# A cross-network tower on one core: the batch's last 64 rows split into a first and a last step of 32 rows

## What was changed

There are 33 steps instead of 32. The last 64 rows of the batch are divided: their first 8 places of each 16 make a new step 0 of 32 rows, 512 columns and 8 gathers, the others a last step 32 of the same size; steps 1 to 31 are the full steps of before. Tiles, evictions and DMAs of the two small steps are half as wide. The first units are written out by hand: (0,0), then both units of (1,0), then (2,0,0), layer 0 of step 1, (2,0,1), and then (1,1). Layer 2 of step 0 also takes its input by `select_hidden`, and all of its tiles are multiplied by VectorE. Step 0 belongs to the last block, so its sums over the dimensions are kept in places of their own until the end (`add_last_halves`; `xsum` and `x3_sum` have one more part). In the steady order, ScalarE orders and squares step s+3 in unit (2,s,1), where it did so in (2,s,0). `top_y` lies in the space of `w0_mirror`.

```diff
...
-STEPS = BATCH // STEP_B
-STEPS_PER_BLOCK = STEPS // BLOCKS
+STEPS = BATCH // STEP_B + 1
+STEPS_PER_BLOCK = BLOCK // STEP_B
...
+def places(s):
+    return ROWS_LO // 2 if s in (0, STEPS - 1) else ROWS_LO
+def first_place(s):
+    return ROWS_LO // 2 if s == STEPS - 1 else 0
+def run(s):
+    return DLOW * places(s)
+def half_columns(s):
+    return ROWS_HI * run(s)
+def part(s):
+    return (s + 1) % STEPS_PER_BLOCK
+def block_of(s):
+    return (s - 1) // STEPS_PER_BLOCK if s > 0 else BLOCKS - 1
+GATHER_ORDER = [(s, i) for s in range(STEPS) for i in range(places(s))]
...
-    order = [(0, 0), (0, 1), (1, 0)]
-    for t in range(STEPS):
+    order = [(0, 0), (1, 0), (0, 1), (2, 0), (0, 2), (1, 1)]
+    for t in range(1, STEPS):
...
-UNITS = [(layer, s, g) for layer, s in GROUPS for g in range(1 if layer == 0 else HALVES)]
-UNITS.insert(3, UNITS.pop(1))
-SELECTED = 5
+UNITS = [(0, 0, 0), (1, 0, 0), (1, 0, 1), (2, 0, 0), (0, 1, 0), (2, 0, 1), (1, 1, 0), (1, 1, 1), (0, 2, 0)]
+SPLIT = 7
+UNITS += [(layer, s, g) for layer, s in GROUPS[6:] for g in range(1 if layer == 0 else HALVES)]
+SELECTED = 7
...
+    if (layer, s) == (2, 0):
+        return [0]
+    return [t % 2, 2] if layer == 0 else [1 - t % 2]
...
-    if layer == 0 or (layer, s) == (1, 0) or (layer, s, g) == (1, 1, 0):
+    if layer == 0 or s == 0 or (layer, s, g) == (1, 1, 0):
...
-PIECES[2:4] = [(UNITS[2], 0, 2), PIECES[3], (UNITS[2], 2, 4)]
+PIECES[SPLIT:SPLIT + 2] = [(UNITS[SPLIT], 0, 2), PIECES[SPLIT + 1], (UNITS[SPLIT], 2, 4)]
...
-            sp.dma_start(idx[:, 0, :], ids[:, 0:GATHERS]).then_inc(idx_in, 16)
+            sp.dma_start(idx[:, 0:places(0)], ids[:, 0:places(0)]).then_inc(idx_in, 16)
...
+            def add_last_halves(layer, s):
+                pool.wait_ge(evacuated, GROUP[layer, s] + 1)
+                rows = [[STEPS_PER_BLOCK * BANK, P], [run(s), ROWS_HI], [places(s), DLOW // 2], [1, places(s)]]
+                out = xsum[layer][:, 1, (s != STEPS - 2) * ROWS_HI:(s != STEPS - 2) * ROWS_HI + ROWS_HI, :]
+                nc.gpsimd.tensor_tensor(out=out.rearrange("p q (d b) -> p q d b", b=ROWS_LO)[:, :, :, first_place(s):
+                                                                                          first_place(s) + places(s)],
+                                        in0=bass.AP(xs[layer], part(s) * BANK, rows),
+                                        in1=bass.AP(xs[layer], part(s) * BANK + run(s) // 2, rows), op=ALU.add
+                                        ).then_inc(last_summed[layer], 1)
+            def add_block(layer, c):
+                if c < BLOCKS - 1:
+                    add_halves(layer, c)
+                else:
+                    add_last_halves(layer, STEPS - 2)
+                    add_last_halves(layer, STEPS - 1)
...
-            for s in range(FIRST_STEPS):
-                for i in range(GATHERS):
-                    gather(s, i)
-            n = FIRST_STEPS * GATHERS
-            while n < FIRST_STEPS * GATHERS + EARLY:
-                gather(n // GATHERS, n % GATHERS)
+            n = 0
+            while GATHER_ORDER[n][0] < FIRST_STEPS:
+                gather(n)
+                n += 1
+            for layer in range(2):
+                add_last_halves(layer, 0)
+            for _ in range(EARLY):
+                gather(n)
                 n += 1
...
-                if (layer, s, g) == (1, 1, 1):
-                    add_halves(0, 0)
-                if (layer, g) == (2, 1) and s % 2 == 1 and s + 1 < STEPS:
-                    add_halves(0, (s + 1) // 2)
-                if (layer, g) == (2, 0) and s % 2 == 0:
-                    add_halves(1, s // 2)
+                if (layer, s, g) == (1, 2, 1):
+                    add_block(0, 0)
+                if (layer, g) == (2, 1) and s % 2 == 0 and s + 2 < STEPS:
+                    add_block(0, s // 2)
+                if (layer, g) == (2, 0) and s % 2 == 1:
+                    add_block(1, s // 2)
...
+                columns = [[1, STEP]] if half_columns(s) == BANK else [[BANK, DHIGH], [1, half_columns(s)]]
+                nc.vector.tensor_tensor(out=by_halves(zv[:, n % RING, 0:tiles, 0:2 * half_columns(s)], s),
+                                        in0=bass.AP(x_ps[slot(unit)], 0, [[STEP, P], [0, tiles], *columns]),
+                                        in1=by_halves(rot[s % SETS][:, first:first + tiles, 0:2 * half_columns(s)], s), op=ALU.mult
...
+                if (layer, s, g) == (1, 0, 1):
+                    evacuate(1, 0)
                     squares(1)
                 if (layer, s) == (0, 1):
                     evacuate(0, 1)
+                    load_x_rep(1, 1, 1)
+                if (layer, s, g) == (2, 0, 1):
                     order(2)
-                    load_x_rep(1, 1, 1)
+                    write_scratch(2, [1])
+                    evacuate(2, 0)
+                    squares(2)
+                if (layer, s) == (0, 2):
+                    evacuate(0, 2)
+                    load_x_rep(1, 2, 0)
+                    load_x_rep(1, 2, 1)
                 if SELECTED <= n + 1 < len(UNITS):
                     fill(n + 1)
-                if g == 0 and n > UNIT[0, 1, 0]:
+                if g == 0 and n > UNIT[0, 2, 0]:
                     evacuate(*GROUPS[GROUP[layer, s] - 1])
-                if layer == 2 and g == 0 and s + 2 < STEPS:
+                if layer == 2 and g == 0 and 0 < s < STEPS - 2:
                     load_x_rep(1, s + 2, 0)
                     load_x_rep(1, s + 2, 1)
-                if (layer, s, g) == (1, 1, 0):
-                    squares(2)
-                if layer == 2 and g == 0 and s + 3 < STEPS:
+                if layer == 2 and g == 1 and 0 < s < STEPS - 3:
                     order(s + 3)
                     squares(s + 3)
 
-                if layer == 1 and s > 0:
+                if layer == 1 and s > 1:
                     load_x_rep(2, s - 1, g)
+                if (layer, s, g) == (1, 2, 0):
+                    order(3)
+                    squares(3)
                 if (layer, s) == (2, STEPS - 2):
                     load_x_rep(2, STEPS - 1, g)
...
+                columns = half_columns(key[1])
+                width = columns // len(banks(*key))
                 for n, bank in enumerate(banks(*key)):
                     for ab in range(2):
                         ins = nc.tensor.matmul(acc[bank][HID * ab:HID * ab + HID, 0:width], weights,
-                                               z[:, ab * BANK + n * width:ab * BANK + (n + 1) * width],
+                                               z[:, ab * columns + n * width:ab * columns + (n + 1) * width],
...
-                    select_hidden(0, 0)
-                    select_hidden(0, 1)
-                if (layer, s, g) == (1, 0, 1):
-                    if first == 0:
-                        select_fields(1)
-                    else:
-                        select_hidden(1, 0)
+                    select_hidden(1, 0, 0)
+                    select_hidden(1, 0, 1)
+                if (layer, s, g) == (2, 0, 0):
+                    select_hidden(2, 0, 0)
+                    select_fields(1)
+                if (layer, s) == (0, 1):
+                    select_hidden(2, 0, 1)
+                if (layer, s, g) == (2, 0, 1):
+                    select_hidden(1, 1, 0)
...
-    by_step = plain("ids").reshape(STEPS, PAIRS, 2, ROWS_LO, FIELDS)
-    arrays["ids"] = np.ascontiguousarray(by_step.transpose(1, 4, 2, 0, 3).reshape(P, STEPS * GATHERS))
+    ids = plain("ids").reshape(-1, ROWS_HI, ROWS_LO, FIELDS)
+    by_step = [ids[-1][:, :ROWS_LO // 2], *ids[:-1], ids[-1][:, ROWS_LO // 2:]]
+    arrays["ids"] = np.ascontiguousarray(np.concatenate(
+        [rows.reshape(PAIRS, 2, -1, FIELDS).transpose(0, 3, 1, 2).reshape(P, -1) for rows in by_step], axis=1))
...
```

More of the change, by code:

```diff
@@ L82, in slot @@
 def slot(unit):
-    return unit % 2 if unit < 4 else (unit + 1) % 2
+    return unit % 2 if unit < SPLIT + 2 else (unit + 1) % 2
 def slot_before(unit):
@@ L157, in small_work @@
 def small_work():
-    work = {(2, 2 * c, 1): ("fold01", c) for c in range(BLOCKS)}
+    work = {(2, 2 * c + 1, 1): ("fold01", c) for c in range(BLOCKS)}
     for q in range(BLOCKS // 2 - 1):
-        t = 4 * q + 4
+        t = 4 * q + 5
         places = [(2, t, 0), (1, t + 2, 0), (2, t + 1, 0), (1, t + 3, 0), (1, t + 4, 0), (2, t + 3, 0), (1, t + 5, 0)]
@@ L229, in build @@
         xs = [sb(f"x{n + 1}_sb", [P, STEPS_PER_BLOCK, BANK]) for n in range(3)]
-        xsum = [sb(f"x{n + 1}_sum", [P, STEPS_PER_BLOCK * ROWS_HI, RUN // 2]) for n in range(2)]
-        x3_sum = sb("x3_sum", [P, 2, STEPS_PER_BLOCK, STEP_B])
+        xsum = [sb(f"x{n + 1}_sum", [P, 2, STEPS_PER_BLOCK * ROWS_HI, RUN // 2]) for n in range(2)]
+        x3_sum = sb("x3_sum", [P, 3, STEPS_PER_BLOCK, STEP_B])
         zv = sb("zv", [P, RING, 2, STEP])
@@ L263, in build @@
         summed = [sem(f"x{n + 1}_summed") for n in range(3)]
```

(94 more changed lines are left out.)

66 lines of the change are left out of this document (33 added, 33 removed).

## The computation

```python
# e: (2048, 32, 16), gathered from 32 embedding tables by ids (2048, 32)
e = jnp.stack([tbl_0[ids[:, 0]], ..., tbl_31[ids[:, 31]]], axis=1)
x0, xk, outs = e, e, []
for W in (W0, W1, W2):             # W0 (32, 32, 64), W1 and W2 (32, 64, 64)
    xk = relu(einsum('bmd,bhd,mhk->bkd', x0, xk, W))
    outs.append(sum(xk, axis=2))
h = concatenate(outs + [dense_ctx], axis=1)      # (2048, 208)
h = relu(h @ W_top1 + b_top1)                    # 512
h = relu(h @ W_top2 + b_top2)                    # 256
y = h @ W_top3                                   # (2048, 1)
```

## Where the time went without the edit

| | us |
|---|---|
| median of 3 runs | 1162.87 (1162.7 to 1163.0) |
| profiled execution, its own time | 1163.36 |
| its span | 1161.6 |

### One profiled run, no edit

The page is one execution under the profiler, slowest core; times in us unless marked ns, Lnnn a source line. Parts: engine busy times, 40 slices in busy tenths (PEclk is TensorE's granted clock), DMA queues, the critical chain, the costliest instruction groups (busy, mean ns, idle before and its releaser), DMA issues.

```text
span 1161.6 us, 17395 instructions
## 1 busy us (share of the span) xinstructions
PE 1112.3 (96%) x6796; PEld 495.4 (43%) x6796; DVE 1097.6 (94%) x566; ACT 322.4 (28%) x525; POOL 944.7 (81%) x676
## 2 busy tenths in 40 slices
PE   1799999999999999999999999999999999999998
PEld 0333333334444443444444444444444444444556
DVE  0699999999999999999999999999999999999995
ACT  1022322232223232232223332322233232323222
POOL 7778888888888888888888888888888888885530
PEclk9999999999999999999999999999999999999999
DMA  3677567666556677556767755776765676766330
GB/s 107 233 254 243 170 196 234 229 229 219 159 199 219 226 228 248 166 174 209 243 213 244 218 174 181 224 234 218 247 197 165 192 239 220 237 211 197 124 73 1
DMA packets 117281, 232.12 MB, mean 200 GB/s; under 512 B 22304, under 2 KB 48048, under 8 KB 117200
## 3 DMA queue, kind: packets, MB, share of 16 engines
q1 hardware_dynamic: 64144, 160.97, 39.7%
q10 hardware_dynamic: 36672, 65.82, 19.5%
q0 software_dynamic: 16384, 4.23, 3.2%
HBM read 157.00 MB, written 8.40 MB: 142 GB/s over the span
## 4 chain that ended last, share of the span: by engine, by line
PE 78%; POOL 9%; DVE 5%; issue 3%; DMA 2%; SPq 1%; ACT 0%; ACTq 0%; POOLq 0%; DVEq 0%
PE acc L695 71%; DVE zv L462 5%; POOL zp L404 5%; POOL emb L390 4%; PE top_ps L823 2%; DMA rot<-x_rows 2%; PE acc L744 1%; PE top_ps L810 1%; PE top_ps L813 1%; SPq L334 1%; PE top_ps L768 1%; SPq L315 0%; DMA x_rows<-x0t 0%; PE top_ps L831 0%; POOL x_sum L415 0%
## 5 line engine op out<-in xcount | busy, mean ns | idle before, releaser
L462 DVE TENSOR_TENSOR zv<-x_ps,rot 128x2048 f32<-128x2048 f32 (+1 forms) x524 | 1077.9, 2132 | 35.7 <-DMA rot<-x_rows 20.9
L695 PE MATMUL acc<-zv,w_sb 128*64 128x512 f32 x3380 | 766.0, 593 | 4.6 <-DVE zv L462 3.8
L390 POOL DMA_INDIRECT emb<-tables,idx x512 | 488.2, 953 | 141.0 <-issue 131.3
L695 PEld LDWEIGHTS acc<-zv,w_sb 128*64 128x64 f32 x3380 | 275.8, 137 | 404.7 <-issue 335.4
L404 POOL TENSOR_TENSOR zp<-rot,x_rep 128x1024 f32<-128x1024 f32 x125 | 416.1, 3329 | 36.3 <-DMA x_rep<-x_sb 19.9
L528 ACT ACTIVATE x_ps<-x_rep 128x1024 f32<-128x1024 f32 x125 | 128.0, 1024 | 238.6 <-DVE zv L462 118.7
L695 PE MATMUL acc<-zp,w_sb 128*64 128x512 f32 x716 | 178.4, 594 | 7.8 <-POOL zp L404 7.8
L695 PE MATMUL acc<-zv,w 128*64 128x256 f32 x1024 | 120.2, 387 | 5.4 <-DVE zv L462 5.3
L695 PEld LDWEIGHTS acc<-zp,w_sb 128*64 128x64 f32 x716 | 54.8, 137 | 109.9 <-issue 81.3
L583 ACT ACTIVATE x_sb<-acc 128x256 f32<-128x256 f32 (+1 forms) x96 | 40.2, 453 | 200.4 <-PE acc L695 200.4
L695 PEld LDWEIGHTS acc<-zv,w 128*64 128x64 f32 x1024 | 71.2, 138 | 52.6 <-DVE zv L462 13.2
(11 more groups left out here) (54 smaller groups left out, 189.4 us busy)
## 6 DMA issues: line engine op xcount, KB each, us to landing
rot<-x_rows SPq DMA_DIRECT2D x256, 512.0 KB, 9.7
x_rep<-x_sb ACTq DMA_DIRECT2D x250, 256.0 KB, 4.1
quad<-x_rows SPq DMA_DIRECT2D x30, 512.0 KB, 3.8
emb<-tables,idx POOLq DMA_INDIRECT x512
x_rows<-x0t SPq DMA_DIRECT2D x248, 32.0 KB
w_sb<-w SPq DMA_DIRECT2D x2, 512.0 KB, 4.8
wt<-w_top SPq DMA_DIRECT2D x1, 512.0 KB, 6.6
wt<-w_top SPq DMA_DIRECT2D x1, 256.0 KB, 5.3
```

Source lines behind the costliest of these rows:

```text
L390: nc.gpsimd.indirect_dma_start(emb[s % EMBS][:, i, :], None, tables, bass.IndirectOffsetOnAxis(ap=idx[:, s, i:i + 1], axis=0)).then_inc(ga ...
L462: nc.vector.tensor_tensor(out=zv[:, n % RING, 0:tiles, :], in0=bass.AP(x_ps[slot(unit)], 0, [[STEP, P], [0, tiles], [1, STEP]]), in1=rot[s ...
L695: ins = nc.tensor.matmul(acc[bank][HID * ab:HID * ab + HID, 0:width], weights, z[:, ab * BANK + n * width:ab * BANK + (n + 1) * width], st ...
```

## Measured

New time over old: 1.0216, so slower.

| | before | after |
|---|---|---|
| median | 1162.82 us (4 runs) | 1188.72 us (4 runs, 1184.6 to 1189.65) |
| ratio | | 1.0216, 95% interval 1.0192 to 1.024 |
| span of the profiled execution | 1161.6 us | 1187.8 us |

The account below looks back on a forecast made before the run. It took TensorE and VectorE as almost completely full, so only idle time at the ends could go. Head -7.2, products +1.3, small step +1.0 and tail -0.9 summed to -5.8 us: 1157.0 us, range 1152.5 to 1161.5.

Parts of the forecast that it names:

- TensorE and VectorE are full, so only their idle time at the ends counts: Whole run: TensorE busy 1112.3 us, VectorE 1097.6 us, neither idling over 8.0 us between 100 and 1080 us.
- the prediction's own pace of 1.25 us: Head: GpSimd's gathers set the pace, one each 1.25 us, 0.95 busy and 0.30 to the next.
- The data of every later step comes 10.0 us earlier, and unit (1,1,0) ends 9.4 us sooner: Head: first step needs 8 gathers, so data come 10.0 us earlier; unit (1,1,0) ends at 66.5, not 75.9 us.
- A net gain of 7.2 us at the head: Head: unit (1,1,0) 9.4 us sooner, but two tiles less done by then, about 2.2 us; net -7.2 us.
- Costs of 1.3 us for 17 more products and 1.0 us for the small step: VectorE's 17 more products at about 0.08 us each, +1.3 us; small step's serial waits and narrower matmuls, +1.0 us.
- the 0.08 us of the forecast: VectorE: claimed cost of each of the 17 more products, about 0.08 us, +1.3 us in all.
- A gain of 0.9 us at the tail: Tail: halving the last step saves half of the last eviction and sum, 1.11 and 0.70 us; -0.9 us.
- The strongest way to slower: Later steps: ordering one unit back makes quad and rotated rows 0.3 us late in 30 steps, 9 us; slower 0.06.

## Looking back

### Why the prediction was wrong

The measured time is 1188.72 us, 2.16% slower; 1157.0 us had been predicted.

**The main cause.** Layer 2 of the small first step was moved ahead of GpSimd's loop of products and gathers, where its two units carry no gathers, so from step 4 on the rows of every step are complete two units later in the order of the work. VectorE, which never waited for rows in the middle of the run, then waited for them 22 times, and its idle time between 120 and 1080 us rose from 7.2 to 22.7 us, 15.5 of the 24.2 us that it idles more. The kernel before with 8 gathers fewer ahead of GpSimd's first product, which makes this lag and nothing else, took 1182.66 us against 1164.14 us (ratio 1.0152) and idled 26.9 us in the middle. The changed kernel with 8 gathers more there idled 6.3 us in the middle and took 1179.57 us.

**TensorE and VectorE are full, so only their idle time at the ends counts.** This is the step that failed. It read TensorE's 1112.3 us and VectorE's 1097.6 us and passed over GpSimd, with 944.7 us and 81%. But each of its gathers is 0.95 us busy with about 0.30 us to the next instruction, as the prediction's own pace of 1.25 us has it. Between 120 and 1080 us in the kernel before, the profile has for GpSimd (what it waited for: total us, times, longest):

```profile
POOL emb L390 <- issue: 109.5, 411, 0.3
POOL emb L390 <- PE acc L695: 7.0, 23, 0.3
POOL zp L404 <- DMA x_rep<-x_sb: 15.9, 2, 12.4
POOL zp L404 <- PE acc L695: 0.9, 1, 0.9
```

The second row's waits are the same 0.3 us after a gather. 825.0 us of busy time and 116.5 us of these gaps are 941.5 of 960 us; real waits are 16.8 us, and all of them come after 1050 us. From the 120th gather to the 504th it waited for nothing longer than 0.3 us, so it had no time to spare there, and 16 gathers took 34.23 us, as long as a step. After the change it waited 18.7 us for `x_rep` between the same two gathers, and they lay 18.8 us further apart (840.2 for 821.4 us). With 8 gathers fewer in the kernel before these waits were 18.4 us and the distance 18.0 us longer; with 8 gathers more in the changed kernel, 1.6 and 1.4 us. A start of VectorE 10 us sooner doesn't make GpSimd sooner: its 56th gather started at 75.2 us after the change and at 72.9 us before, its 72nd at 118.8 and at 104.3 us, and its 504th of 512 at 1060.0 and at 1026.7 us. The Trainium skill says, in Perfetto Trace Analysis, section Identifying the Most-Contended Engine, that for GpSimd the occupancy percentage is also a fair measure of how close one is to roofline. This trace differs for a stream of indirect DMAs: the percentage was 86 in the middle (825.0 of 960 us), and 98 with the gaps.

**The data of every later step comes 10.0 us earlier, and unit (1,1,0) ends 9.4 us sooner.** The part on unit (1,1,0) was right: it ended near 66.2 us, 66.5 us had been forecast. For the rows it held up to step 3, whose last gather started 9.9 us earlier. It failed from step 4 on, whose gathers all stand between GpSimd's products: 2.3 us earlier at step 4, 15.3 us later at step 31. And 10 us were too few even at step 3. Half a step less of VectorE's work stood ahead of its layer 0, so VectorE was ready for it at 99.7 us and not at 117.9 us, 18.2 us sooner. Its ordering, which ScalarE does behind the stall told below, started only 6.3 us sooner (88.81 for 95.12 us), 13.6 us after the start of the last gather, and VectorE waited 4.36 and 1.15 us for its rotated rows. These waits are not the gather lag: with 8 more gathers ahead and GpSimd's product of unit (1,1,1) given to VectorE they were 4.12 and 1.85 us.

**A net gain of 7.2 us at the head.** Up to 60 us VectorE idles 7.5 us less; up to 120 us it idles 3.5 us more (41.8 for 38.3 us). Besides the rows of step 3 there is a stall that the sum left out: unit (1,2,0) takes its input from layer 0 of step 2 by a DMA. In the old order layer 2 of step 0 stands between layer 0 of step 2 and unit (1,2,0), and hides the way from the one to the other. In the new order nothing stands there: ScalarE evicts at 77.71 us, loads `x_rep` by DMA and can fill `x_ps` only at 83.92 us, and VectorE waits 6.39 us. This stall hangs on GpSimd too. With 16 and not 8 gathers ahead of GpSimd's first product, its product of unit (1,1,1) ended at 81.2 us, TensorE met it ahead of layer 0 of step 2, and the stall was 17.66 us; with that product given to VectorE it was 4.40 us, and the kernel took 1169.32 us.

**Costs of 1.3 us for 17 more products and 1.0 us for the small step.** VectorE's busy time rose by 2.0 us, 0.12 us a product; the 0.08 us of the forecast stood on no row. The 1.0 us for the small step wasn't measured by itself. The small steps without the new order of units made the kernel 0.38% slower (1168.40 for 1164.14 us). They bring no gain alone, since VectorE then waits for step 1's rows at the start.

**A gain of 0.9 us at the tail.** The last eviction and sum took 0.53 and 0.43 us for 1.11 and 0.70 us, as forecast. But VectorE's idle time from 1080 us on rose by 5.3 us. Of these 2.3 us lie ahead of the last 81.6 us, in steady work. With the small last step and the old order of units the rise was 0.8 us, with 8 more gathers ahead in the changed kernel 2.9 us, and with GpSimd's product of unit (1,1,1) given to VectorE besides 2.0 us. So 2.4 of the 5.3 us go with the lag; what makes the rest of it wasn't tried.

**The strongest way to slower: the rows come 0.3 us late in each of 30 steps, since their ordering moves one unit back; 1166 us.** The place was right, cause and size were not. With the ordering alone put back, from step 4 on, the kernel took 1189.18 us, as ScalarE then only waited longer for the gathers, 229.6 us for 50.1 us in the middle. The lateness there is of the gathers, and it cost 0.78 us for each step of the middle (35.01 less 34.23 us).

That the middle grows by as much as GpSimd waits for `x_rep` is measured. What stays open is why the lag brings these waits back in every step and not once. The trace fits a loop: late gathers make late rotated rows, VectorE's layer 0 and the eviction after it come late, so does the DMA into `x_rep`, and for that GpSimd waits before it can go on to its next gathers (16 waits in the middle, where it had 2). That each link waits is seen; that the loop as a whole sets the pace is argued. Moving the ordering back together with the 8 more gathers wasn't tried.

### What to carry to other kernels

An engine that issues many small DMAs can be full where its busy share reads 86%: add the gap behind each of them before calling it slack, and when work is moved ahead of an engine's loop, count what else that loop carried in those turns. A pipeline that starts earlier gains only if each engine that feeds it does too; else the lead of the feeder shrinks, here from 21.1 to 18.0 us from the ordering of rows to VectorE's readiness for them, and all of the gain and more is lost in small waits. Where independent work stood between a result and its use by DMA, moving that work away lays the DMA bare.

### What the runs showed of the hardware

- The granted TensorE clock was 1.00 in all stretches read of the kernel before. In the changed one TensorE idled 7.11 us up to 87.42 us, and the clock was 0.69 in the stretch from 80 to 90 us, 0.97, 0.88 and 0.78 in the next three of 10 us, and 1.00 from 120 us to 1080 us. That is a part of each stretch at the lower of the two levels, 1.2 for 2.4 GHz. VectorE was busy 10.00 of 10 us in the stretch with 0.78, so little of the loss can lie there; this is argued and not tried.
- A product half as wide costs VectorE little more than half: 0.69 us for 128x512 against 1.23 us for 128x1024.
- GpSimd's gathers of embedding rows, back to back, start 1.25 us apart: 0.95 us busy and 0.30 us to the next.
- TensorE's busy time rose from 1112.3 to 1130.5 us though the work stayed nearly the same; between the 120th and the 504th gather, at a clock of 1.00, it was 828.3 us for 817.5 us with 5052 and 5048 matmuls, so it follows the waits as well as the work.
